# Layer 1's cross attention: turned mix, division on GpSimd, output weights in three 16-bit pieces

## What was changed

- **Mix turned**: `v` is stationary and two heads of `PT` that share it stream past at once (256 columns), so the mix comes out as columns by rows, the way `leave` needs it. The column of ones, `turn_out`, `turn_cat`, `catT` and ACT's `normalize` go.
- **Division**: ACT's exponential also writes its sum (`accum_out`); DVE takes the reciprocal of the four sums, and GpSimd multiplies P by it before it is turned. `turn_p` on PE waits for GpSimd (`shared`).
- **Rounding turned**: `scale_out(m)` on DVE multiplies the mix from PSUM by the smoothing scale, now one value per partition and head, and clips; `quantize(m)` does the remaining four steps. The score banks, P and `catb` become three deep; `score` and `exponentials` run one group further ahead.
- **Output weights** as three 16-bit pieces whose sum they are: `leave` makes 12 products of 16 bits instead of 4 of 32 bits. GpSimd makes the pieces in phase `L1a`, 4 instructions for each batch, from quarters of `wproj` that SP loads behind everything else.
- **Root**: the scaling by `wscale` moves into the root's added constant (`floor`), so that `divide` loses its middle instruction. `spread_smooth` goes.

```diff
@@ masked_attention
         def _(sp):
             if meanwhile is not None:
                 meanwhile.load(sp)
-                meanwhile.spread_smooth(sp)
+                meanwhile.load_quarters(sp)
...
-            with pool.Fori(0, B) as b:
-                pool.wait_ge(normed.sem, normed.after(b))
-                add_bias(kit, pool, b, bo[:, :]).then_inc(biased.sem, 1)
+                for b in range(B):
+                    pool.wait_ge(normed.sem, normed.after(b))
+                    add_bias(kit, pool, b, bo[:, :]).then_inc(biased.sem, 1)
+                    meanwhile.split_pool(pool, b)
@@ L1xWeights
-        sp.dma_start(self.wp[:, :, :], chunked(dram["L1_xattn_wproj"])).then_inc(self.loaded, 16)
-        sp.dma_start(self.smooth_rows[:, :], ...)
+        sp.dma_start(self.smooth[:, :], dram["L1_xattn_proj_smooth"].rearrange("(h p) -> p h", p=128), ...)
...
+    def load_quarters(self, sp):
+        for i in range(self.QUARTERS):
+            if i >= 2:
+                sp.wait_ge(self.quarter_split.sem, (i - 1) * heads // self.SPLIT_HEADS)
+            sp.dma_start(self.quarter[:, i % 2, :, :], rows[:, i * heads:(i + 1) * heads, :]).then_inc(self.quarter_loaded[i], 16)
+    def split_pool(self, pool, b):
+        if inside == 0:
+            pool.wait_ge(self.quarter_loaded[quarter], 16)
+        step(pool.tensor_copy(first, raw))
+        step(pool.tensor_tensor(raw, raw, first, ALU.subtract))
+        step(pool.tensor_copy(second, raw))
+        pool.tensor_tensor(third, raw, second, ALU.subtract).then_inc(self.quarter_split.sem, 1)
@@ L1_xattn, tensor
                 def turn_p(m):
-                    pe.wait_ge(p_ready.sem, p_ready.after(b, m + 1))
+                    pe.wait_ge(shared.sem, shared.after(b, m + 1))
...
                 def mix(m):
-                    if m >= 1:
-                        pe.wait_ge(o_read.sem, o_read.after(b, m))
+                    if m >= 2:
+                        pe.wait_ge(o_read.sem, o_read.after(b, m - 1))
                     for j, _, _, g in heads(m):
-                        last = pe.matmul(mix_bank[j // 2][:, ...], PT[:, m % 2, j * 128:(j + 1) * 128], v[:, g, :], ...)
+                        if j % 2 == 0:
+                            last = pe.matmul(mix_bank[m % 2][:, j * 128:(j + 2) * 128], v[:, g, :], PT[:, m % 2, j * 128:(j + 2) * 128], ...)
...
                 def leave(m):
-                    pe.wait_ge(catT_ready.sem, catT_ready.after(b, m + 1))
+                    pe.wait_ge(cat_ready.sem, cat_ready.after(b, m + 1))
                     for j in range(4):
-                        last = pe.matmul(y_bank[:, 0:D], catT[:, j, :], wp[:, 4 * m + j, :], ...)
+                        for i in range(PIECES):
+                            last = pe.matmul(y_bank[:, 0:D], catb[:, m % 3, j * 128:(j + 1) * 128], wp[:, 4 * m + j, i, :], ...)
...
                 turn_p(0)
+                score(2)
                 for m in range(MG):
                     mix(m)
-                    if m + 2 < MG:
-                        score(m + 2)
+                    if m + 3 < MG:
+                        score(m + 3)
+                    elif m + 3 - MG < 2 and not last_batch:
+                        make(m + 3 - MG)
                     if m + 1 < MG:
                         turn_p(m + 1)
                     if m >= 2:
                         leave(m - 2)
-                    if m >= 1:
-                        turn_out(m - 1)
+                if not last_batch:
+                    make(2)
                 leave(MG - 2)
                 if not last_batch:
-                    make(2)
-                turn_out(MG - 1)
-                if not last_batch:
                     make(3)
                 leave(MG - 1)
@@ scalar
-                        last = act.activation(P[:, m % 2, ...], made_bank[m % 2][...], ACT.Exp, bias=top[...])
+                        last = act.activation(P[:, m % 3, ...], score_bank[m % 3][...], ACT.Exp, bias=top[...], accum_out=total[:, h:h + 1])
...
+        @block.gpsimd
+        def _(pool):
+            with pool.Fori(0, B) as b:
+                for m in range(MG):
+                    pool.wait_ge(inv_ready.sem, inv_ready.after(b, m + 1))
+                    rows = P[:, m % 3, :].rearrange("p (h k) -> p h k", h=4)
+                    pool.tensor_tensor(rows, rows, total[:, 4 * m:4 * m + 4].unsqueeze(2).to_broadcast([128, 4, 128]), ALU.mult).then_inc(shared.sem, 1)
@@ vector
             def divide(b, n):
                 step(dve.reciprocal(part, part))
-                step(dve.tensor_scalar(part, part, wscale[:, KIND[n]:KIND[n] + 1], None, ALU.mult))
...
                 def invert(m):
+                    dve.wait_ge(p_ready.sem, p_ready.after(b, m + 1))
+                    dve.reciprocal(part, part).then_inc(inv_ready.sem, 1)
+                def scale_out(m):
+                    dve.wait_ge(mixed.sem, mixed.after(b, m + 1))
+                    dve.tensor_tensor(cat, mix_bank[m % 2], smooth[:, 4 * m:4 * m + 4] spread, ALU.mult).then_inc(o_read.sem, 1)
+                    step(dve.tensor_scalar(yc[:, 0:512], cat[:, :], E4M3_TOP, -E4M3_TOP, ALU.min, ALU.max))
...
                     turn_x(b + 1)
+                invert(0)
+                maxima(2)
                 for m in range(MG):
-                    invert(m)
-                    if m + 2 < MG:
-                        maxima(m + 2)
+                    if m + 1 < MG:
+                        invert(m + 1)
+                    scale_out(m)
+                    if m + 3 < MG:
+                        maxima(m + 3)
                     elif m == MG - 1 and not last_batch:
                         sum_squares(b + 1, 0)
                     quantize(m)
```

More of the change, by code:

```diff
@@ L1592, in masked_attention @@
         maskb = ph.sb("maskb", [128, 2, 4, 128], BF16)
+        if meanwhile is not None:
+            meanwhile.open_split(ph)
         dve_own, made_once = ph.sem("dve_own"), ph.sem("made_once")
@@ L1791, in load, with open_split @@
             sp.dma_start(affine[:, 1, i:i + 1], dram[f"L1_xattn_{n}ln_b"].rearrange("(p a) -> p a", a=1)).then_inc(self.loaded, 16)
[L1793 to L1799, removed]
+    def open_split(self, ph):
+        heads = 2 * self.NH // self.QUARTERS
+        self.quarter = ph.sb("wp_quarter", [128, 2, heads, D])
+    def load_quarters(self, sp):
+        heads = 2 * self.NH // self.QUARTERS
+        rows = chunked(self.kit.dram["L1_xattn_wproj"])
+        for i in range(self.QUARTERS):
[3 more added lines that the diff above has]
+    def split_pool(self, pool, b):
+        heads, n = 2 * self.NH // self.QUARTERS, self.SPLIT_HEADS
+        quarter, inside = divmod(b * n, heads)
+        if inside == 0:
+            pool.wait_ge(self.quarter_loaded[quarter], 16)
+        raw = self.quarter[:, quarter % 2, inside:inside + n, :]
+        first, second, third = (self.wp[:, b * n:(b + 1) * n, i, :] for i in range(self.PIECES))
+        step = Steps(pool, self.pool_own)
+        step.restart()
+        step(pool.tensor_copy(first, raw))
+        step(pool.tensor_tensor(raw, raw, first, ALU.subtract))
+        step(pool.tensor_copy(second, raw))
+        pool.tensor_tensor(third, raw, second, ALU.subtract).then_inc(self.quarter_split.sem, 1)
     def prepare_vector(self, dve, step, b, at_b):
@@ L3245, in turn_p @@
                     act.copy(PT[:, m % 2, :], flip_bank[m % 2][:, :]).then_inc(pT_ready.sem, 1)
-                def normalize(m):
-                    act.wait_ge(inv_ready.sem, inv_ready.after(b, m + 1))
-                    for j in range(4):
-                        last = act.activation(cat[:, j * d:(j + 1) * d], mix_bank[j // 2][:, (j % 2) * (d + 1):(j % 2) * (d + 1) + d],
-                                              ACT.Copy, scale=osum[:, j:j + 1])
-                    last.then_inc(o_read.sem, 1)
-                def turn_cat(m):
-                    act.wait_ge(cat_turned.sem, cat_turned.after(b, m + 1))
-                    act.copy(catT[:, :, :], turn_bank[:, 0:256].bitcast(BF16)).then_inc(catT_ready.sem, 1)
                 turn_hat(0)
@@ L3277, in batch @@
                 turn_p(0)
+                exponentials(2)
                 for m in range(MG):
[L3279 removed]
                     if m + 1 < MG:
                         turn_p(m + 1)
[L3282 to L3287 removed]
+                    if m + 3 < MG:
+                        exponentials(m + 3)
+                    elif m + 3 - MG < 2 and not last_batch:
+                        square_of(b + 1, m + 3 - MG)
                 if not last_batch:
@@ L3290, in batch @@
                     root_of(b + 1, 0)
-                turn_cat(MG - 1)
-                if not last_batch:
                     square_of(b + 1, 2)
```

148 lines of the change are left out of this document (71 added, 77 removed).

## The computation

```python
def _div_clamp_fp8(x, scale):            # rounds to the grid of an 8-bit float
    y = jnp.clip(x / scale, -448, 448)
    return _fp8_roundtrip(y.astype(bfloat16))
def _gqa(q, k, v):                       # 16 query heads, 8 key heads of 128
    p = softmax(einsum('bsghd,btgd->bghst', q, k) / sqrt(128))
    return einsum('bghst,btgd->bsghd', p, v)
ln_out = _ln(x);  q, qx, k, v = linear of the rounded ln_out;  kx, vx = linear of ctx
q, k, qx, kx = _ln over each head's 128 values
cat  = concatenate([_gqa(q, k, v), _gqa(qx, kx, vx)])       # 32 heads of 128
catq = _div_clamp_fp8(cat, proj_smooth)                     # one scale per column
out  = einsum('bsi,oi->bso', catq, wproj) * scales          # 4096 -> 256
```

## Where the time went without the edit

| | us |
|---|---|
| median of 3 runs (lowest to highest) | 4074.97 (4071.1 to 4079.12) |
| span of the profiled execution | 4068.7 |
| phase `L1a` in it, about | 1006 to 1210 |
| phase `L1x` (the changed one) in it, about | 1210 to 2485 |
| from one turn of `L1x` to the next (14 of them) | 77.87 (8 times) or 79.49 (6 times) |

### One profiled run, no edit

One profiled execution on the slowest core, in us unless ns is written; L12 is line 12 of the kernel. 1 busy time (PEld: TensorE's weight loads), 2 busy tenths in 40 slices (PEclk: granted clock), 3 DMA queues, 4 the chain that ended last, 5 costly groups with the idle time before them and its releaser, 6 DMA issues. The chain is left out here.

```text
span 4068.7 us, 79292 instructions
## 1 busy us (share of the span) xinstructions
PE 3377.5 (83%) x29375; PEld 2455.3 (60%) x29376; DVE 2602.7 (64%) x6900; ACT 1760.7 (43%) x3973; POOL 111.9 (3%) x129
## 2 busy tenths in 40 slices
PE   7899999444878889889988984788987899778899
PEld 6566665212655666566666663567877776545788
DVE  6555555787776777777767667767881387575133
ACT  2244444575435666666666663233332244220011
POOL 2000000000000000000000000001100000000000
PEclk9899999655989999999999997897788899988599
DMA  2000000000300000000000003000000000150100
GB/s 91 28 22 22 15 22 7 0 0 26 125 23 2 1 3 1 1 3 1 1 3 1 1 2 89 1 1 19 15 8 0 0 1 0 35 143 20 42 10 10
DMA packets 85654, 81.21 MB, mean 20 GB/s; under 512 B 12528, under 2 KB 78704, under 8 KB 84848
## 3 DMA queue, kind: packets, MB, share of 16 engines
q1 hardware_dynamic: 84288, 77.68, 6.3%
q10 hardware_dynamic: 1200, 1.11, 0.1%
HBM read 76.67 MB, written 2.11 MB: 19 GB/s over the span
## 5 line engine op out<-in xcount | busy, mean ns | idle before, releaser
L3085 PE MATMUL bank<-L1w_w,L1x_xqT 128*128 128x512 f32 x640 | 304.3, 599 | 2.1 <-DVE L1x_xqT L3340 2.1
L3148 PE MATMUL bank<-L1w_wp,L1x_catT 128*128 128x256 f32 x1024 | 244.0, 381 | 12.0 <-ACT L1x_catT L3256 12.0
L3346 DVE TENSOR_REDUCE L1x_ssq<-L1x_square 128x4 f32<-128x512 f32 x192 | 131.6, 685 | 148.2 <-ACT L1x_square L3218 143.9
L1046 DVE TENSOR_REDUCE L0x_top<-bank 128x4 f32<-128x512 f32 x256 | 159.1, 683 | 104.4 <-PE bank L972 101.2
L1031 ACT ACTIVATE L0x_P<-bank,L0x_level 128x512 f32<-128x512 f32 x256 | 155.1, 688 | 157.5 <-PE bank L992 157.5
L3250 ACT ACTIVATE L1x_cat<-bank,L1x_osum 128x128 f32<-128x128 f32 x512 | 146.4, 368 | 170.3 <-DVE L1x_osum L3377 170.3
L3148 PEld LDWEIGHTS bank<-L1w_wp,L1x_catT 128*128 128x128 f32 x1024 | 186.8, 190 | 49.2 <-ACT L1x_catT L3256 15.0
L3133 PE MATMUL bank<-L1x_v,L1x_PT 128*128 128x129 f32 x1024 | 147.2, 286 | 65.7 <-ACT L1x_PT L3245 65.7
L3107 PEld LDWEIGHTS bank<-ident,L1x_hat 128*128 128x128 f32 x768 | 91.0, 143 | 151.6 <-DVE L1x_hat L3356 115.2
L3228 ACT ACTIVATE L1x_hatT<-bank,L1w_affine 128x512 f32<-128x512 f32 x192 | 148.7, 774 | 70.7 <-PE bank L3107 68.6
L3218 ACT ACTIVATE L1x_square<-bank 128x512 f32<-128x512 f32 x192 | 115.6, 602 | 133.8 <-PE bank L3085 133.8
(11 more groups left out here) (649 smaller groups left out, 7940.3 us busy)
## 6 DMA issues: line engine op xcount, KB each, us to landing
L0x_mask<-in_maskrows SPq DMA_DIRECT2D x16, 512.0 KB, 3.4
L3w_wg<-in_L_ffn_Wg SPq DMA_DIRECT2D x8, 704.0 KB, 8.8
L3w_wu<-in_L_ffn_Wu SPq DMA_DIRECT2D x8, 704.0 KB, 10.3
L1w_wp<-in_L_xattn_wproj SPq DMA_DIRECT2D x1, 4096.0 KB, 30.1
L3x_ctxT<-in_ctxT SPq DMA_DIRECT2D x32, 128.0 KB, 2.1
L3w_wd<-in_L_ffn_Wd SPq DMA_DIRECT2D x8, 512.0 KB, 9.3
L0x_ctxT<-in_ctxT SPq DMA_DIRECT2D x16, 128.0 KB, 2.9
L1w_w<-in_L_xattn_wq SPq DMA_DIRECT2D x1, 2048.0 KB, 9.6
```

The costliest lines, as they stand in the source:

```text
L1046: dve.tensor_reduce(self.top[:, s, 16 * c + 4 * r:16 * c + 4 * r + 4], self.work_bank[r][:, :].rearrange("p (h k) -> p h k", h=4), X, ALU.max,
L3085: last = pe.matmul(made_bank[n % 4][:, :], inputs(SOURCE[n], k), w[:, k, 4 * n:4 * n + 4, :], start=(k == 0), stop=(k == C - 1))
L3148: last = pe.matmul(y_bank[:, 0:D], catT[:, j, :], wp[:, 4 * m + j, :], start=(m == 0 and j == 0), stop=(m == MG - 1 and j == 3))
```

## On the chip

The kernel now needs 2.2% less time.

| | before | changed |
|---|---|---|
| median, us (lowest to highest) | 4073.03 (4070.45 to 4079.12) | 3984.5 (3983.41 to 3986.08) |
| ratio (95% interval) | | 0.9779 (0.9765 to 0.9792) |
| span of the profiled execution | 4068.7 | 3984.3 |
| L1x, a turn (mean of 14; the short ones) | 78.57; 77.87 | 72.60; 71.97 |
| first to last mix; last mix to first flip; flip to the next first mix | 30.1; 12.7; 35.1 | 28.1; 8.2; 35.7 |

The change gains 88.5 us between the medians, 2.2%; 4013 was forecast. The spans of the two profiled executions differ by 84.4: L1x between its residuals (DVE's addition of a finished batch to `x`, once a turn) gives 91.6 and its first turn 5.9, L1a takes 11.8, and the phases whose code is the same differ by 5.2 one way (ahead of L1a's first residual) and 3.8 the other, as they do between executions.

The account below looks back on a forecast made before the run. PE was taken as the bound before, DVE in the mix steps after. Terms of −4.8 us a turn make −77 over 16 turns; +15 in L1a gives −62, so 4075 becomes 4013, range 3980 to 4085.

Parts of the forecast that it names:

- Mechanism of the loop: Mix half: DVE's clip waits for GpSimd's product, DVE becomes the bound at 4.0 us a step; −1.5 a turn.
- the first rival: Mix half: DVE is not held by GpSimd, step about 3.87, nothing held in L1a, total 3994 us; chance 0.10.
- Pieces: Output weights: each 16-bit product takes 0.107, so `leave` with 12 of them takes 1.28 us, a gain of 0.45.
- Behind the last mix: PE from last mix to the next turn's first flip: 8.15 us for 12.72, −4.57 a turn.
- Start of the half: First mix, with `invert(0)` behind `xqT` in DVE's list: 2.1 us later a turn.
- GpSimd's product: Division in the mix half: GpSimd's product of 512 columns takes 1.12 us, kept between 1.0 and 2.2.
- The rival's slope: Slow GpSimd product: each 0.1 us costs 9.6, later 12.8; at 2.2 the total is about 4140; chance 0.13.
- Norms: PE's four waits for `hat` shrink by 0.26 each as `divide` loses an instruction: −1.05 us a turn.
- Clock: PE's new idle time of 2.8 makes the clock fall in two turns of three: +0.2 us a turn.
- The rival of two falls in each turn: PE idles in each step, so its clock falls twice a turn: +25 to +40, total 4045 us; chance 0.12.
- L1a: Making the pieces holds DVE's small steps (+9) and delays one residual (+6): +15 us in all.
- The rival of 40 to 60: L1a pays 40 to 60 us as GpSimd also holds DVE's norm and sums, total 4055; chance 0.12.

Follow-up runs that it names:

- e1: Changed kernel with DVE taking the maxima of group m+3 ahead of the clip of group m: 3969.8 us, ratio 0.9751 to the kernel before.
- e9: Changed kernel with output weights left whole in 32 bits, no pieces made in L1a: 4033.6 us, ratio 0.9924 to the kernel before.
- e4: Changed kernel with the turn's first reciprocal ahead of DVE's product for xqT instead of behind it: 3955.0 us, ratio 0.972 to the kernel before.
- e11: Changed kernel with GpSimd making its product twice for each group, first into an unread tile: 4073.3 us, ratio 0.9997 to the kernel before.
- e7: Kernel before with only the new root, so the division loses its middle instruction: 4039.6 us, ratio 0.9921 to the kernel before.
- c0: The changed kernel itself run again on the chip of the other runs: 3985.0 us, ratio 0.9785 to the kernel before.
- e2: Changed kernel with reciprocals, and so GpSimd's products, two groups ahead instead of one: 3968.5 us, ratio 0.975 to the kernel before.
- e3: Changed kernel with maxima ahead of the clip and reciprocals two groups ahead, both together: 3945.7 us, ratio 0.9698 to the kernel before.
- e8: Changed kernel with maxima before clip, reciprocals two ahead, the first ahead of xqT, pieces two batches later: 3907.4 us, ratio 0.9612 to the kernel before.

## Review

### Why the prediction was right, step by step

- **Mechanism of the loop: half right.** The step was forecast at 4.0 by the held clip, and came at 3.87. The clip is held as the earlier trace rows told, with an end 0.29 behind the product (0.30 taken). But e1 shows that a step of 3.85 to 3.95 stands without it: a loop through PE like the first rival's, whose step I had priced at 3.87 and set at one in ten, exists beside it. It spans two steps and has `leave` and DVE's rest in it, which the rival's list had not, so it was luck that the rival's number was met; the rival's premise, that DVE is not held, is false. The two loops are equal within 0.1. The trace alone hardly tells them apart, since both give the measured number; it took the removal of each and of both. First to last mix: −2.0 for −1.5, most of it in the first step (3.45 for 4.0).
- **Pieces: right.** 1.31 for 1.28 (12 × 0.107); half an instruction of 32 bits, as the earlier trace rows had it. e9 gives their worth, 45 to 58 us net.
- **Behind the last mix: right.** 8.23 for 8.15, −4.49 for −4.57; the largest term.
- **Start of the half: right in place, small in size.** +1.88 for +2.1; e4 shows the place in DVE's list as the cause of 1.16 of it; the other 0.72 stays with the reciprocal moved.
- **GpSimd's product: right.** 1.04 for 1.12. The Trainium skill's rate (GPSIMD Engine Reference, section 3.1) led to an estimate of 1.38; the figure there is for an addition of 2048 columns, not a product, and the measurement decides for 1.04. The rival's slope was 9.6 to 12.8 us for each 0.1; e11 gives 88 for 1.12, so 8, with its long turns.
- **Norms: mis-sized.** −1.05 was four waits times 0.26; e7 measures −1.3, since three of the four waits shrink by 0.23 to 0.27 and one, where two divisions stand in one chain, by twice that (0.99 to 0.46), as the prediction had allowed.
- **Clock: wrong sign of the term.** Forecast +0.2 a turn, measured 0.70 before and 0.63 after, so −0.07. Both halves of the argument hold, one by one: the norms' shorter waits alone take the long turns away (e7), and the new idle time of 2.52 brings 0.63 back (e4 takes it away). I had counted the second without the first. The rival of two falls in each turn is out: 7 turns of 14 are long.
- **L1a: right sum, wrong parts.** +15 forecast, +11.8 measured (12.4 in c0), so the sum came near by luck. The rival of 40 to 60 is out. The late residual is +5.9 (taken +6). But +0.55 in each of 16 batches was wrong: over nine batches in the middle the phase is no longer at all (96.1 for 96.0), since GpSimd's work falls beside steps that read PSUM and reductions, which keep their time. Where GpSimd catches up without a pause, two turns are 1.1 and 1.6 longer: a two-input step of 16 columns takes 1.03 beside GpSimd's subtraction. The last two turns before the end of the phase add 0.7 to 3.1 from execution to execution, and differ by up to 3.2 among the runs without pieces too (before, e7, e9).

The terms of a turn then: −2.0 − 4.5 + 1.9 − 1.3 − 0.1 = −6.0, and 78.57 − 72.60 = 5.97; −4.8 was forecast. Of the 28 us between 4013 and 3984.5, 20 lie in L1x by the trace (97.5 gained for 77), 3 in L1a, and 2 are the kernel before, which ran at 4073 here for the 4075 that I started from. The last 3 no trace accounts for: the medians differ by 4.1 more than the spans of the profiled executions, while the phases that the change doesn't touch cost 1.4 on balance.

### What to carry to other kernels

Where an engine that is busy 80% hands a step to another, write down every loop that goes through the pair (the one through the shared engine, the one through the consumer and back) with its length: two loops of nearly equal length hide each other, and taking away one shows little of what both cost (0.38 and 1.56 us off the shortest turn in e1 and e2, 2.57 in e3). The first thing in an in-order list behind a long wait decides the start of a pipeline: one reciprocal moved ahead of one product (e4) gave 24 to 30 us, over a quarter of what the whole change gave. And an idle time of the matrix engine costs twice when its clock falls behind it (in e4 1.2 us a turn by itself and 0.6 by the clock), so an edit that lengthens or shortens one can be worth more than its length.

### What the runs showed of the hardware

- Beside a GpSimd product or subtraction DVE can be held: the clip (one input from SBUF, 32 bits in and 16 out) is held until 0.28 to 0.29 behind the product's end (0.79 for 0.43), and a step of 16 columns with two inputs in SBUF is held as well (1.03 for 0.17); maxima and products that read PSUM keep their 0.69. The Trainium skill (SBUF — State Buffer, section "Who interferes with whom") lets GpSimd block steps with two inputs in SBUF and some `tensor_scalar` steps, and never reductions; these rows agree.
- GpSimd's product with a spread operand of 4 values takes 1.04 for 512 columns, its subtraction 1.16, its cast to 16 bits 0.61.
- No turn of L1x is long where PE's longest idle time in a turn is 1.8 (e4, e7, e8; granted clock 1.00 over 14 turns). Where one of 2.0 or more stands in each turn, some are, but how many differs: 6 of 14 in the kernel before, 7 in the changed kernel, 11 in e9 and 2 in e1, these three with the same 2.52.
